# Expert block: the down product in three rounded products, two chunks behind

**Trace summary.** How to read it: one execution, slowest core, us unless ns; L and a number is a source line. 1 busy time by engine, 2 the same in 40 slices (tenths; PEclk the granted TensorE clock), 3 DMA queues, 4 the chain that set the end, 5 groups by cost and what they waited for, 6 DMA issues and landing times.

```text
span 1593.4 us, 22211 instructions
## 1 busy us (share of the span) xinstructions
PE 1415.3 (89%) x7946; PEld 1113.4 (70%) x7946; DVE 926.7 (58%) x1352; ACT 621.1 (39%) x826; POOL 272.2 (17%) x206
## 2 busy tenths in 40 slices
PE   4888898888699999776878878999999999999997
PEld 4788898887588888654557656666666666666664
DVE  4667766767425656422488325666666666666663
ACT  3545544544224434311212114444444444444441
POOL 0333223333012121100212001111111111111111
PEclk9999999999789999887789898999999999999999
DMA  6222212221110111001611008999999999999971
GB/s 239 61 81 61 80 60 60 76 64 41 34 40 27 53 34 45 27 0 34 251 46 39 20 33 343 391 336 344 340 339 340 347 346 332 347 332 338 345 260 30
DMA packets 79336, 263.48 MB, mean 165 GB/s; under 512 B 6696, under 2 KB 42792, under 8 KB 54568
## 3 DMA queue, kind: packets, MB, share of 16 engines
q1 hardware_dynamic: 75720, 254.65, 44.0%
q0 software_dynamic: 3584, 8.39, 2.2%
HBM read 254.63 MB, written 8.39 MB: 165 GB/s over the span
## 4 chain that ended last, share of the span: by engine, by line
PE 48%; DVE 2%; issue 1%; DMA 0%; ACT 0%; DVEq 0%; POOLq 0%; SPq 0%; ACTq 0%; POOL 0%
PE ps L1241 14%; PE ps L43 11%; PE ps L44 10%; PE ps L45 10%; PE ps L1232 2%; DVE c_hsl L1443 1%; PE ps L1217 0%; DVE c_best_at L1412 0%; DVE c_hs L1403 0%; DMA c_s_raw<-in_su 0%; PE ps L1169 0%; DVE c_wel L1465 0%; DVE c_best_at L1415 0%; DVE c_xn L1367 0%; ACT all_xth L1293 0%
## 5 line engine op out<-in xcount | busy, mean ns | idle before, releaser
L1465 DVE TENSOR_TENSOR c_wel<-c_slots,c_weh 128x2048 fp32r<-128x2048 f32 x128 | 287.0, 2284 | 0.0
L1331 ACT ACTIVATE c_weh<-c_slots 128x2048 fp32r<-128x2048 f32 x128 | 242.6, 1909 | 40.8 <-PE ps L45 40.8
L43 PE MATMUL ps<-c_weh,c_xgtl 128*128 128x512 f32 x512 | 229.7, 449 | 4.3 <-DVE c_xgtl L1469 4.3
L1241 PE MATMUL ps<-c_slots,c_ht 128*128 128x512 f32 x512 | 230.3, 593 | 0.8 <-DVE c_ht L1460 0.8
L44 PE MATMUL ps<-c_wel,c_xgth 128*128 128x512 f32 x512 | 203.6, 398 | 0.0
L45 PE MATMUL ps<-c_weh,c_xgth 128*128 128x512 f32 x512 | 203.5, 397 | 0.0
L1460 DVE COPY c_ht<-ps 128x512 f32<-128x512 f32 x64 | 44.3, 692 | 207.8 <-PE ps L1232 207.8
L1241 PEld LDWEIGHTS ps<-c_slots,c_ht 128*128 128x128 f32 x512 | 96.1, 190 | 96.9 <-issue 91.7
L1319 ACT ACTIVATE c_gelu_e<-ps 128x512 f32<-128x512 f32 x64 | 38.3, 599 | 243.8 <-PE ps L45 243.8
L43 PEld LDWEIGHTS ps<-c_weh,c_xgtl 128*128 128x128 f32 x512 | 97.2, 190 | 42.8 <-issue 19.9
L44 PEld LDWEIGHTS ps<-c_wel,c_xgth 128*128 128x128 f32 x512 | 97.3, 190 | 28.7 <-issue 11.2
(11 more groups left out here) (250 smaller groups left out, 3389.5 us busy)
## 6 DMA issues: line engine op xcount, KB each, us to landing
c_slots<-in_wg SPq DMA_DIRECT2D x64, 1024.0 KB, 6.9
c_slots<-in_wu SPq DMA_DIRECT2D x64, 1024.0 KB, 7.5
c_slots<-in_wd SPq DMA_DIRECT2D x64, 1024.0 KB, 8.6
ctxT_raw<-in_ctxT SPq DMA_DIRECT2D x32, 385.5 KB, 3.8
ctx_raw<-in_ctx SPq DMA_DIRECT2D x32, 384.0 KB
b_wqk_raw<-in_attn_wq SPq DMA_DIRECT2D x10, 256.0 KB, 3.0
b_wqk_raw<-in_attn_wk SPq DMA_DIRECT2D x10, 256.0 KB, 3.4
b_wv_raw<-in_attn_wv SPq DMA_DIRECT2D x9, 256.0 KB, 4.1
```

Of the source, the lines that this page charges most:

```text
L43: pe.matmul(out, wl, xh, start=start, stop=False)
L1241: mm = pe.matmul(ps[:, 5, :], ht[:, n % 2, k, :], slots[:, n, 2, k, :], start=(n == 0 and k == 0), stop=(n == NI - 1 and k == 3))
L1331: act.activation(weh[:, a, n % 2], slots[:, n, a], ACT.Copy).then_inc(we_hi, 1)
L1465: dve.tensor_tensor(wel[:, a, n % 2], slots[:, n, a], weh[:, a, n % 2].bitcast(F32), ALU.subtract).then_inc(we_lo, 1)
```

**Old kernel.**

- three timed runs: 1596.26, 1601.45, 1603.18 us; median 1601.45 us
- profiled execution (its span, the only time that the profile gives of it): 1593.4 us
- TensorE busy, whole span: 1415.3 us (89%)
- VectorE busy: 926.7 us (58%)
- ScalarE busy: 621.1 us (39%)
- GpSimd busy: 272.2 us (17%)
- from 1020 to 1540 us, each stretch of 40 us: TensorE busy 40.00 us, granted clock 1.00, VectorE busy 24 to 26 us, 330 to 351 GB/s

**Task.**

```python
E, C, D, I = 16, 128, 512, 2048            # experts, rows per expert, width, hidden width
scores = softmax(flat_x @ gate_w.T).T
topk_weight, topk_idx = top_k(scores, C)
xg = flat_x[topk_idx]                      # the rows that each expert takes
g = einsum('ecd,eid->eci', xg, Wg)
u = einsum('ecd,eid->eci', xg, Wu)
h = gelu(g) * u
eo = einsum('eci,edi->ecd', h, Wd) * topk_weight[..., None]
flat_out = zeros_like(flat_x).at[topk_idx].add(eo)
out = flat_out + shared(x)                 # a dense layer of the same kind for all tokens
```

**Patch.** The down weights and the turned hidden rows are split into high and low halves as well, and the down product becomes three rounded products. The low halves of all three weight tiles are written over the raw weights in the slot; so a slot is loaded again when TensorE has used it, no longer when it has been split. The rows of an expert get two pairs of buffers, and the loops are unrolled by two experts for that. The down product of a chunk lags two chunks instead of one and stands between the gate and the up product. Turning the next expert's rows moves from the last chunk (n = 3) to n = 2, and `weigh` of the expert before moves on VectorE from n = 0 to n = 2. GpSimd's program is not touched. Declarations of semaphores, the removed load order and lines that only rename are left out below.

```diff
--- before.py
+++ after.py
@@ -1016,7 +1016,7 @@
 
 
     sb = Map(nc, free)
-    slots = sb("c_slots", [P, NI, 3, 4, 512], F32)
...
@@ -1044,11 +1044,16 @@
     weight, token = sb("c_weight", [C, E], F32), sb("c_token", [C, E], U32)
 
 
+    in_place = Map(nc, free)
+    slots_lo = [in_place(f"c_slots_lo{n}", [P, 3, 4, 512], F32R) for n in range(NI)]
     weh = nc.alloc_sbuf_tensor_at("c_weh", [P, 2, 2, 4, 512], F32R, offset=free - 2 * KD * T * 4)
-    wel = nc.alloc_sbuf_tensor_at("c_wel", [P, 2, 2, 4, 512], F32R, offset=free + NI * 3 * 4 * 512 * 4)
+    after_hs = Map(nc, free + NI * 3 * 4 * 512 * 4)
+    wdh = after_hs("c_wdh", [P, 2, 4, 512], F32R)
+    xgth, xgtl = after_hs("c_xgth", [P, 2, KD, C], F32R), after_hs("c_xgtl", [P, 2, KD, C], F32R)
+    assert after_hs.offset <= free + NI * 3 * 4 * 512 * 4 + KI * T * 4
     ex = Map(nc, x_at)
-    gelu_e, h, ht = ex("c_gelu_e", [C, 2, D], F32), ex("c_h", [C, 2, D], F32), ex("c_ht", [P, 2, 4, C], F32)
-    xgth, xgtl = ex("c_xgth", [P, KD, C], F32R), ex("c_xgtl", [P, KD, C], F32R)
+    gelu_e, h = ex("c_gelu_e", [C, 2, D], F32), ex("c_h", [C, 2, D], F32)
+    hth, htl = ex("c_hth", [P, 2, 4, C], F32R), ex("c_htl", [P, 2, 4, C], F32R)
     assert ex.offset <= x_at + G * D * 4
     gather_at, scatter_at = sb("c_gather_at", [C, 1], U32), sb("c_scatter_at", [C, 1], U32)
...
@@ -1111,40 +1116,32 @@
                         sp.dma_start(out[bass.ds((gg * 2 + h) * P, P), :], y[:, h, :]).then_inc(y_out[h], 16)
 
                 for n in range(EARLY, NI):
-                    for a in range(2):
+                    for a in range(3):
                         load_slot(0, n, a)
...
+                def reload(e, n, a):
+
+                    used = (g_ps, u_ps, d_used)[a]
+                    v = (e - 1) * NI + n + 1
+                    sp.wait_ge(used, v if isinstance(v, int) else sp.snap(v))
+                    load_slot(e, n, a)
+
+                def behind(e, first, last):
+
+                    for n in range(NI):
+                        if not last:
+                            reload(e + 1, n, 0)
+                        if n < 2 and not first:
+                            reload(e, n + 2, 2)
+                        elif n >= 2 and not last:
+                            reload(e + 1, n - 2, 2)
+                        if not last:
+                            reload(e + 1, n, 1)
+
+                behind(0, True, False)
+                with sp.Fori(1, E - 1) as e:
+                    behind(e, False, False)
+                behind(E - 1, False, True)
                 sp.wait_ge(scattered, 16 * E)
             @block.tensor
@@ -1217,49 +1214,55 @@
                         mm = pe.transpose(ps[:, 6, k * P:(k + 1) * P], xg[:, k * P:(k + 1) * P], ident[:, :])
                     mm.then_inc(xgt_ps, 1)
 
-                def times_rows(e, n, a):
-
-                    pe.wait_ge(we_lo, 2 * (e * NI + n) + a + 1)
+                def times_rows(e, par, n, a):
+
+                    pe.wait_ge(we_lo[a], e * NI + n + 1)
                     for k in range(KD):
-                        mm = products(pe, ps[:, n % 2 * 2 + a, :], (xgth[:, k, :], xgtl[:, k, :]), (weh[:, a, n % 2, k, :], wel[:, a, n % 2, k, :]), k == 0, k == KD - 1)
+                        mm = products(pe, ps[:, n % 2 * 2 + a, :], (xgth[:, par, k, :], xgtl[:, par, k, :]),
+                                      (weh[:, n % 2, a, k, :], slots_lo[n][:, a, k, :]), k == 0, k == KD - 1)
                     mm.then_inc((g_ps, u_ps)[a], 1)
 
...
                 def down(e, n):
-                    pe.wait_ge(ht_ready, e * NI + n + 1)
-                    pe.wait_ge(slot_in[n][2], (e + 1) * 16)
+                    pe.wait_ge(ht_lo, e * NI + n + 1)
+                    pe.wait_ge(we_lo[2], e * NI + n + 1)
                     if n == 0:
                         pe.wait_ge(eo_ready, e)
                     for k in range(4):
-                        mm = pe.matmul(ps[:, 5, :], ht[:, n % 2, k, :], slots[:, n, 2, k, :], start=(n == 0 and k == 0), stop=(n == NI - 1 and k == 3))
+                        mm = products(pe, ps[:, 5, :], (hth[:, n % 2, k, :], htl[:, n % 2, k, :]),
+                                      (wdh[:, n % 2, k, :], slots_lo[n][:, 2, k, :]), n == 0 and k == 0, n == NI - 1 and k == 3)
                     mm.then_inc(d_used, 1)
 
-                def expert(e, first, last):
+                def expert(e, par, first, last):
 
                     pe.wait_ge(xgt_ready, e + 1)
                     for n in range(NI):
-                        before = (e, n - 1) if n else (e - 1, NI - 1)
-                        times_rows(e, n, 0)
-                        if n or not first:
-                            turn(*before)
-                        times_rows(e, n, 1)
-                        if n == NI - 1 and not last:
+                        times_rows(e, par, n, 0)
+                        if n >= 2:
+                            down(e, n - 2)
+                        elif not first:
+                            down(e - 1, n + 2)
+                        if n:
+                            turn(e, n - 1)
+                        elif not first:
+                            turn(e - 1, NI - 1)
+                        if n == 2 and not last:
                             turn_rows(e + 1)
-                        if n or not first:
-                            down(*before)
+                        times_rows(e, par, n, 1)
 
                 turn_rows(0)
-                expert(0, True, False)
-                with pe.Fori(1, E - 1) as e:
-                    expert(e, False, False)
-                expert(E - 1, False, True)
+                expert(0, 0, True, False)
+                with pe.Fori(0, E // 2 - 1) as ee:
+                    expert(ee * 2 + 1, 1, False, False)
+                    expert(ee * 2 + 2, 0, False, False)
+                expert(E - 1, 1, False, True)
+                down(E - 1, 2)
                 turn(E - 1, NI - 1)
                 down(E - 1, NI - 1)
 
@@ -1318,36 +1321,50 @@
                         act.wait_ge(h_ready, e * NI + n - 1)
                     act.activation(gelu_e[:, n % 2, :], ps[:, n % 2 * 2, :], ACT.Gelu).then_inc(e_gelu, 1)
 
-                def turned_rows(e):
+                def turned_rows(e, par):
                     act.wait_ge(xgt_ps, e + 1)
-                    act.wait_ge(u_ps, e * NI)
-                    act.activation(xgth[:, :, :], ps[:, 6, :].rearrange("p (k n) -> p k n", k=KD), ACT.Copy).then_inc(xgt_hi, 1)
-
-                def split_expert(e, n):
-                    for a, used in ((0, g_ps), (1, u_ps)):
-                        act.wait_ge(slot_in[n][a], (e + 1) * 16)
-                        if not (isinstance(e, int) and e == 0 and n < 2):
-                            act.wait_ge(used, e * NI + n - 1)
-                        act.activation(weh[:, a, n % 2], slots[:, n, a], ACT.Copy).then_inc(we_hi, 1)
-
-                def expert(e, last):
+                    if not isinstance(e, int) or e >= 2:
+                        act.wait_ge(u_ps, (e - 1) * NI)
+                    act.activation(xgth[:, par], ps[:, 6, :].rearrange("p (k n) -> p k n", k=KD), ACT.Copy).then_inc(xgt_hi, 1)
+
+                def split_weights(e, n, a):
+                    act.wait_ge(slot_in[n][a], (e + 1) * 16)
+                    if not (isinstance(e, int) and e == 0 and n < 2):
+                        act.wait_ge((g_ps, u_ps, d_used)[a], e * NI + n - 1)
+                    hi = wdh[:, n % 2] if a == 2 else weh[:, n % 2, a]
+                    act.activation(hi, slots[n][:, a], ACT.Copy).then_inc(we_hi[a], 1)
+
+                def turned_hidden(e, n):
+                    act.wait_ge(ht_ps, e * NI + n + 1)
+                    if not (isinstance(e, int) and e == 0 and n < 2):
+                        act.wait_ge(d_used, e * NI + n - 1)
+                    act.activation(hth[:, n % 2], ps[:, 4, :].rearrange("p (k n) -> p k n", k=4), ACT.Copy).then_inc(ht_hi, 1)
+
+                def expert(e, par, first, last):
                     for n in range(NI):
-                        if n < NI - 1:
-                            split_expert(e, n + 1)
-                        elif not last:
-                            split_expert(e + 1, 0)
+                        if not (last and n == NI - 1):
+                            for a in range(2):
+                                split_weights(*((e, n + 1) if n < NI - 1 else (e + 1, 0)), a)
                         gelu_expert(e, n)
-                    if not last:
-                        turned_rows(e + 1)
+                        split_weights(e, n, 2)
+                        if n:
+                            turned_hidden(e, n - 1)
+                        elif not first:
+                            turned_hidden(e - 1, NI - 1)
+                        if n == 2 and not last:
+                            turned_rows(e + 1, 1 - par)
 
                 act.wait_ge(su_ps, 2 * KI)
-                split_expert(0, 0)
```

(119 more changed lines are left out.)

**Predicted.** TensorE was taken to set the pace of the expert stage; waits and slow matmuls add 8.8 us in each of 14 experts, 123 us, less 40 us for the rounded down product: 83 us longer, 1684 us, range 1640 to 1712.

**After the run.** Change in run time: +5.0%.

The changed kernel takes 1676.78 us (median, 1675.19 to 1678.55) against 1598.86 us for the kernel before on the same chip: 5% slower, ratio 1.0501, 95% interval 1.047 to 1.0532. The profiled execution has a span of 1676.3 us, that of before 1593.4 us.

What follows compares the result with a forecast made beforehand.

Steps and rivals of the forecast that it cites:

- The wait was named and sized: Expert stage, chunk 2: TensorE waits up to 7.5 us for the gathered rows in experts 1 to 14; 6.3 taken.
- From weighing to gather 3.84 us: GpSimd's order: time from the weighing's start to the gather's issue, read from the kernel before.
- From issue to landing 8.9 us: Gather of the next expert's rows: median landing time in the kernel before; with 3.84 us, 12.7 us together.
- the prediction's chain: GpSimd gathers the next rows only behind the scatter, which waits for the weighing; rows land 12.7 us after the weighing starts.
- TensorE is slow behind a wait: Matmuls after each wait for the rows: twelve take 5.28 us against 2.81, so 2.5 us lost an expert.
- The rounded down product saves 40 us: Down product on TensorE as twelve rounded matmuls: 0.62 us less in each of 64 chunks, 40 us.
- Neither VectorE nor the loads bind: Expert stage: VectorE needs at most 34.4 us an expert against TensorE's about 36; loads have two chunks of lead.
- 123 less 40: Whole kernel: 8.8 us added in each of 14 experts, 123 us, less 40 us saved: 83 us longer.
- Its rival: Weighing and gather run much earlier, so the gather is in time; 40 us saved, about 1560 us; chance of faster 0.05.

**Why the prediction was right, and which of its terms were off.**

The forecast was 1684 us, slower, and the measured time is 1676.78 us against 1598.86 us before.

**The main cause.** The changed kernel is slower because TensorE waits for the gathered rows of the next expert in 14 of the 16 experts, 6.95 us each. GpSimd issues the gather of the rows of expert e + 1 only behind the scatter of expert e - 1, and that waits for VectorE's weighing; the change put the weighing and TensorE's use of the rows into the same chunk of an expert. With the gather alone put ahead of the scatter, and all else as changed, TensorE has no such wait and the kernel took 1548.24 us: this order costs 128.5 us.

**The wait was named and sized: the rows 12.7 us behind the weighing, up to 7.5 us of waiting an expert, of which 6.3 us were taken because the loads would pause.** In the wait read most closely the rows came 12.1 us behind the weighing and TensorE waited 6.83 us; the mean is 6.95 us. The sum was near, its two parts were not. From weighing to gather 3.84 us had been carried over from the kernel before and became 7.82 us, because GpSimd's operations now run beside VectorE's splits. From issue to landing 8.9 us became 4.2 us. That the two errors cancelled is luck in part; they also hang together, since the traffic of the weight loads keeps the rows back. Starting the weighing 1.7 us earlier left the time at 1675.06 us, and a GpSimd chain shorter by one operation besides at 1678.45 us. With the plain float32 down product put back instead, TensorE came some 0.6 us later to the turn, but the wait stayed at 6.9 us and the kernel took 1717.1 us. In the changed kernel and these three the rows were turned 6.8 to 7.2 us behind the issue of the load of the down weights (one expert read in each), although the gather took between 4.2 and 8.8 us to land. Only when, with the weighing earlier and GpSimd's chain shorter, the loads of two weight tiles were moved out of the stretch as well did the wait fall, from 6.55 to 3.1 us, and the time to 1608.38 us. So the prediction's chain named what must be done before the rows can come, but not all that set the length of the wait; what moving the loads alone would give was not run. The Trainium skill, page "DMA: Bandwidth & Descriptors", section on SWDGE, HWDGE and iDMA, says that a DMA engine takes turns between the queues of the two kinds of issue; that weight loads in flight delay the gather fits it.

**TensorE is slow behind a wait: 2.5 us an expert.** Right in kind; it was 2.3 us in the mean (44.59 us an expert, less 35.30 without the wait, less 6.95), and 2.2 us in the expert read most closely. Behind its 6.83 us wait twelve matmuls took 4.49 us and the next twelve 2.73 us; eight of the first dozen started at least 0.42 us apart, the others 0.23 us. The granted clock from 1180 to 1220 us is 0.91, and 1.00 where the wait is gone; with the loads held back, the slow stretch behind a wait shows 0.50 and a stretch at full pace 1.00, the levels of 1.2 and 2.4 GHz. The Trainium skill, page "TensorE: Matmul & The Clock Gate", section on what is actually happening, tells of these two levels and that idleness brings the lower; the trace agrees.

**The rounded down product saves 40 us.** As a statement on the product's form this was right: with the gather ahead, the kernel takes 1588.44 us with the plain float32 down product and 1548.24 us with the three rounded ones, 40.2 us apart. As the whole of the gain it was too small: everything else that the change does saved about 8 us more (1596.51 us before against 1588.44 us), so the gain was 48 us. Part of it can be seen in the order of TensorE's work: in the kernel before twelve matmuls took 2.81 us; now the up product is followed at once by the next gate product, and in such a run of 24 the later dozen took 2.73 us. That is 0.08 us a chunk of the 0.15 us that went (38.40 less 37.79 us an expert, by four). Where the rest comes from is open.

**Neither VectorE nor the loads bind.** Right. With the gather ahead of the scatter, and so without the wait, VectorE was busy for 37.98 of 40 us and the loads brought 370 GB/s, and TensorE still worked all 40 us.

**The sum.** 14 times 9.3 us is 130 us added, less 48 us saved: 82 us. Measured were 77.9 us between the medians and 82.9 us between the profiled spans. The forecast had 123 less 40, both 7 to 8 us too small, so that they cancelled; that the total is so near is luck in part. Its rival, a gather in time after all and 1560 us, did not come true; such a kernel is the one with the gather put ahead of the scatter, at 1548.24 us.

**The place of the turn.** With the turn of the rows and the copies behind it put back into the last chunk, and GpSimd's order left alone, the kernel took 1573.21 us. So the change pays with either cure; moving the turn alone leaves 1.3 us of waiting an expert, as the gather takes 7.2 us to land when the loads run on at 359 GB/s.

**What to carry to other kernels.**

When a change moves the use of a fetched tile or the step that releases it, follow the fetch through the order of the engine that issues it, also where that engine's code is untouched: here a chain of 12.7 us had been hidden, as the rows were wanted 24.6 us behind the weighing. Price a short wait of TensorE with the slow matmuls behind it, here 2.3 us on 6.95. And before shortening a chain of small operations, look at what its transfer shares the DMA engines with: 1.7 us and a further 2.2 us gained ahead of the gather brought nothing until the loads beside it were moved.

**What the runs showed of the hardware.**

- A GpSimd operation of 0.19 us took up to 2.13 us when a split of VectorE (two operands in the on-chip memory, 2.28 us) was running, and ended within 0.2 us of the split's end. The issue of an indirect transfer was stretched too, from 1.61 to 3.48 us and from 1.03 to 2.90 us, and ended 0.9 to 1.5 us behind the split's end. The Trainium skill, page "SBUF — State Buffer", section on the two separate sides, says that the two engines share a pair of ports as an exclusive lock, which a VectorE operation with two inputs there holds against GpSimd operations that read it; the small operations agree.
- The time from issue to landing of the same gather was 4.2 us in the changed kernel, 8.8 us when it was issued earlier beside the loads, and 5.3 us with two weight loads moved away. The issue itself is part of it, 1.03 us in the first and 2.9 us in the other two.
- Matmuls of the same shape came 0.233 us apart in short runs (twelve in 2.80 us) and 0.227 us apart in the later part of a run of 24. What makes the difference was not tried.
- Waits of nearly the same length can cost differently: of two waits of 2.92 and 2.99 us one left the granted clock at 1.00 and cost 0.2 us more, the other brought it to 0.50 and cost 1.8 us more. Of the 14 waits in that kernel, 2.86 to 4.05 us long, five cost 0.2 us more and nine 1.8 us. After waits of 6.95 us it was 2.3 us in the mean.
